# ViT tower: weights fetched two rows to a partition in one transfer, patches fetched in 1536-byte pieces to match

## The chip, the cores and the metric

One Trainium2 chip, all 8 of its cores. The 64 images are shared out, 8 to a core, but each core also needs keys and values of all 64, so every core reads the whole weight arrays and all patches. The metric is the device time of the slowest core in microseconds.

## The reference

```python
# x: (64, 3, 128, 128) -> 64 patches (n) of 768 features for each of 64 images (b)
flat = x.reshape(b_, 3, ND, P, ND, P).transpose(0, 2, 4, 1, 3, 5).reshape(b_, N, INF)
q = einsum('bnf,nfd->bnd', flat, Wq) + bq          # Wq, Wk, Wv: (64, 768, 192), one matrix a patch
k = einsum('bnf,nfd->bnd', flat, Wk) + bk
v = einsum('bnf,nfd->bnd', flat, Wv) + bv
scores = einsum('bnd,cnd->nbc', q, k) / sqrt(192)  # images attend to images, patch by patch
attn = einsum('nbc,cnd->bnd', softmax(scores), v)
att = layernorm(attn) * ln_g + ln_b + flat @ p1_w + p1_b
h = ((((att @ w0 + b0) @ w1 + b1) @ w2 + b2) @ w3 + b3) @ w4 + b4
h = softmax(h + att @ p2_w + p2_b, axis=2)
h = concatenate([cls_tok, h], axis=1)              # 65 tokens
h = h + state_space_scan(layernorm(h))             # 192 x 16 states, over the tokens, then Wout
h = h + int8_ffn(layernorm(h))
```

## The kernel before, in words

All arithmetic is float32 but for small pieces in bf16. The five matrices w0 to w4 and p1_w are first multiplied together on TensorE (`fold_all`, L447): the patches' part of the result is `pf`, 768 x 192, made from `p1t` (p1_w transposed, 96 partitions x 1536) by 12 products, two for each of six blocks of 128 features.

Then come 32 pairs of patches (`NPAIR`). For a pair n the keys and queries of both patches are computed by `kq(n, part)` (L490), the values by `values(n, part)` (L515), each summed over six blocks of 128 features (`KT`). The weights of a pair stand in one of three slots of `ring`: first wkq (keys and queries side by side), then wv. The patches stand in `xring`, three slots of two pairs. A partition holds one feature of each block: in HBM `wkq[n, i]` and `wv[n, i]` are the two halves (blocks 0 to 2, blocks 3 to 5), 128 rows each, a row being one partition's 9216 bytes (wkq) or 4608 bytes (wv); `x[i]` has 128 rows of 6144 bytes for two pairs.

Every four quarters of the pairs (`GROUP_PAIRS`, 8 pairs) form a group, whose normalisation, state-space scan and FFN are threaded as hooks between the steps of later pairs (`group_hooks`, `schedule`); the last group's work follows the last pair alone. `ORDER` is that list, and every engine walks it.

SyncE issues all large transfers, in one program (L365 to L413): fold weights, p1t, then for each pair the patches (every second pair, L390), wkq in two transfers (L401, after `kq_done` of the pair that had the slot), and wv of the pair before in two (`load_values`, L372, after `v_done`). They share one queue, first in, first out. TensorE waits for each half on a semaphore of its own: `kq_loaded[slot][half]`, `v_loaded[slot][half]`. GpSimd copies the core's own images out of `xring` (`keep_own`, L1114) after `x_loaded`.

Of the kernel before, what the change touches and what calls it, by code (L numbers as in the profile page):

```python
# [182 lines left out]
def vit_tower(nc, a, out):  # L183
    with ExitStack() as ctx:
# [125 lines left out]
        w4_loaded, w2_loaded, w1_loaded, w0_loaded, p1_loaded, wout_loaded = (  # L310
            sem(s) for s in ("w4_loaded", "w2_loaded", "w1_loaded", "w0_loaded", "p1_loaded", "wout_loaded"))
        w3_loaded = [sem(f"w3_loaded{i}") for i in range(3)]
        kq_loaded, v_loaded = ([[sem(f"{name}{s}{i}") for i in range(2)] for s in range(RING)] for name in ("kq_loaded", "v_loaded"))
        x_loaded = [sem(f"x_loaded{i}") for i in range(XRING)]
        bv_loaded = [sem(f"bv_loaded{i}") for i in range(2)]
        stored = sem("stored")
# [47 lines left out]

        @block.sync  # L365
        def _(sp):
            def load_values(n):
                if n >= RING:
                    sp.wait_ge(v_done, n - RING + 1)
                at = (n % RING * 3 + 2) * PIECE  # L370
                for i in range(2):
                    sp.dma_start(ring[:, at + i * PIECE // 2:at + (i + 1) * PIECE // 2],  # L372
                                 a["wv"][n, i]).then_inc(v_loaded[n % RING][i], 16)

            sp.dma_start(w4, a["w4"]).then_inc(w4_loaded, 16)
            for i in range(3):
                chunks = slice(2 * i, 2 * i + 2)
                sp.dma_start(w3t[:, chunks, :], a["w3t"][:, chunks, :]).then_inc(w3_loaded[i], 16)
            sp.dma_start(w2t, a["w2t"]).then_inc(w2_loaded, 16)
            sp.dma_start(w1t, a["w1t"]).then_inc(w1_loaded, 16)  # L380
            sp.dma_start(w0t, a["w0t"]).then_inc(w0_loaded, 16)
            sp.dma_start(p1t, a["p1t"]).then_inc(p1_loaded, 16)
            for n in range(NPAIR + 1):
                if n < NPAIR and n % 2 == 0:
                    i = n // 2
                    slot = 2 * (i % XRING)
                    if i >= XRING:
                        sp.wait_ge(v_done, n - 2 * XRING + 2)
                        sp.wait_ge(x_kept, n - 2 * XRING + 2)
                    sp.dma_start(xring[:, slot:slot + 2, :, :, :].rearrange("p n k e c -> p (n k e c)"),  # L390
                                 a["x"][i]).then_inc(x_loaded[i % XRING], 16)
                if n == NPAIR - 1:
                    load_values(n - 1)
                if n < NPAIR:
                    if n == RING - 1:
                        sp.wait_ge(fold_ps, KT)
                    elif n >= RING:
                        sp.wait_ge(kq_done, n - RING + 1)
                    for i in range(2):
                        at = ((n % RING) * 3 + i) * PIECE  # L400
                        sp.dma_start(ring[:, at:at + PIECE], a["wkq"][n, i]).then_inc(kq_loaded[n % RING][i], 16)  # L401
                if n not in (0, RING, NPAIR - 1):
                    load_values(n - 1)
                if n == RING - 1:
                    sp.wait_ge(fold_ps, 3 * KT)
                    sp.dma_start(wout[:, :, :], a["wout"]).then_inc(wout_loaded, 16)
                    sp.wait_ge(weff_ps, 1)
                    load_values(n)
                if n < NPAIR and n == GROUP_OF[n].p0:
                    g = GROUP_OF[n]  # L410
                    if g.g > 2:
                        sp.wait_ge(attn_ready, g.g - 2)
                    sp.dma_start(bv_ring[0:g.M, g.g % 2, :],  # L413
                                 a["bv"][OWN * (g.t0 - 1):OWN * (g.t0 - 1) + g.M, :]).then_inc(bv_loaded[g.g % 2], 16)

        @block.tensor
        def _(pe):
# [29 lines left out]
            def fold_all():  # L447
# [30 lines left out]
                last.then_inc(crow_ps, 1)  # L478
                for i in range(KT):
                    pe.wait_ge(fold_copied, 3 * KT + i - 1)  # L480
                    for h in range(2):
                        last = mm(ps_w[i % 2][:, 0:D], p1t[:, h, i * 128:(i + 1) * 128], weff[:, h, :], h == 0, h == 1)
                    last.then_inc(fold_ps, 1)
                pe.wait_ge(consts_ready, 4)
                pe.wait_ge(gw_raw, 1)
# [4 lines left out]
            def kq(n, part):  # L490

                if part == 0:
                    pe.wait_ge(x_loaded[n // 2 % XRING], 16 * (n // 2 // XRING + 1))
                    pe.wait_ge(psum_zero, 4)
                    if n:
                        pe.wait_ge(kq_copied, n)
                chunks = range(part * KT // 2, (part + 1) * KT // 2) if n == NPAIR - 1 else range(KT) if part == 2 else ()
                if part < 2:
                    pe.wait_ge(kq_loaded[n % RING][part], 16 * (n // RING + 1))
                    for k in range(part * KT // 2, (part + 1) * KT // 2):  # L500
                        for e in range(2):
                            mm(ps_kq[64 * e:64 * e + NB, 0:D], xring[:, n % (2 * XRING), k, e, :], weights(n, k, e)[0],
# [12 lines left out]
            def values(n, part):  # L515
                if part == 0 and n:
                    pe.wait_ge(v_copied, n)
                for k in ((0, 1, 2), (3,), (4, 5))[part] if n == NPAIR - 1 else (2 * part, 2 * part + 1):
                    if k % (KT // 2) == 0:
                        pe.wait_ge(v_loaded[n % RING][k // (KT // 2)], 16 * (n // RING + 1))  # L520
                    for e in range(2):
                        last = mm(ps_v[64 * e:64 * e + NB, 0:D], xring[:, n % (2 * XRING), k, e, :], weights(n, k, e)[2],
                                  k == 0, k == KT - 1)
# [562 lines left out]
        def _(pool):  # L1086
# [27 lines left out]
            def keep_own(n):  # L1114
# [1 line left out]
                g = GROUP_OF[n]  # L1116
                j = n - g.p0
                if n % 2 == 0:
                    pool.wait_ge(x_loaded[n // 2 % XRING], 16 * (n // 2 // XRING + 1))
                if n == 0:  # L1120
                    pool.wait_ge(fold_ps, 4 * KT)
                if g.g > 2 and n == g.p0:
# [99 lines left out]
```

## Time and profile before

| | |
|---|---|
| median of 3 runs | 472.91 us (472.40 to 473.12) |
| the profiled execution | 476.41 us, span of its slowest core (core 0) 474.9 us |
| spans of the eight cores | 469.9 to 474.9 us |
| TensorE products, weight loads | busy 392.0 us (83%), 292.8 us (62%) |
| VectorE, ScalarE, GpSimd | 135.2, 106.8, 25.4 us |
| main DMA queue | 22576 packets, 137.44 MB |
| chain that ended last | DMA 39%, PE 38%, SyncE's issue 7%, VectorE 7% |

A packet is one run of bytes that a DMA engine moves; the 4-byte ones close a transfer on an engine. GB/s is what all 16 DMA engines of the core moved, and their share is the time in which they had a packet in hand: a share of 100% at a low rate means slow packets, not missing ones. A packet is booked where it starts, so shares of short stretches can pass 100%. The chain follows each wait back to what ended it; in it stand for the most part the waits for wkq and TensorE's own work.

### The profile page before, as it was taken

The page shows a single profiled execution, that of the slowest core. Times are in us where ns is not written, and L with a number is a line of the kernel's source. Part 1 is how long each engine was busy: PE and PEld are TensorE (multiplying, and loading weights), DVE is VectorE, ACT ScalarE, POOL GpSimd, SP SyncE. Part 2 cuts the span into 40 slices and gives each one's busy share as a digit, 9 for nine tenths or more (in the row PEclk, how much of TensorE's full clock was granted, in tenths as well). Part 3 has the DMA queues.
Part 4 walks back from the last instruction along what each step waited for, and adds up shares of the span by engine and source line. Part 5 has one row for each costly group of instructions (what it writes and reads, how often), then busy time and mean ns, then how long its engine had stood idle before and what let it go on. Part 6 is the DMA issues. An engine that isn't in the chain of part 4 may idle for free.

```text
span 474.9 us, 10965 instructions; the slowest of 8 cores (469.9 to 474.9 us)
## 1 busy us (share of the span) xinstructions
PE 392.0 (83%) x4520; PEld 292.8 (62%) x4520; DVE 135.2 (28%) x384; ACT 106.8 (22%) x356; POOL 25.4 (5%) x94
## 2 busy tenths in 40 slices
PE   0979999698986879998668989997589899987494
PEld 0979977466654557776435767765357577755372
DVE  4000011013220237520001457300013492101394
ACT  1021111014201144121001353111013431111450
POOL 0000000010000100010010100100101001100000
PEclk9989999899997998999778899999789899999558
DMA  7999999999999999999999999999999999980000
GB/s 196 271 326 329 321 336 330 325 332 332 332 330 330 337 326 338 329 332 334 333 325 332 338 328 340 330 332 331 327 332 331 345 335 333 329 285 25 1 1 8
DMA packets 23862, 139.22 MB, mean 293 GB/s; under 512 B 2867, under 2 KB 4166, under 8 KB 15238
## 3 DMA queue, kind: packets, MB, share of 16 engines
q1 hardware_dynamic: 22576, 137.44, 87.7%
q10 hardware_dynamic: 1238, 1.09, 1.0%
q8 instruction: 37, 0.61, 0.5%
q14 instruction: 11, 0.09, 0.1%
HBM read 138.12 MB, written 0.40 MB: 292 GB/s over the span
## 4 chain that ended last, share of the span: by engine, by line
DMA 39%; PE 38%; SPq 7%; DVE 7%; issue 3%; ACT 3%; POOL 2%; ACTq 1%; POOLq 0%; DVEq 0%
DMA ring<-in_wkq 33%; PE ps_w L419 13%; PE ps_kq L419 9%; PE ps_o L419 7%; DMA bffn_bc<-in_bffn 5%; PE ps_v L419 5%; SPq L401 3%; SPq L413 2%; DVE work L1018 2%; ACT d_stack L803 2%; PE ps_mix L419 2%; SPq L372 2%; PE ps_att L419 1%; DVE work L1026 1%; PE ps_att L533 1%
## 5 line engine op out<-in xcount | busy, mean ns | idle before, releaser
L419 PE MATMUL ps_kq<-ring,xring 128*8 128x96 f32 (+1 forms) x2304 | 124.3, 298 | 35.5 <-DMA ring<-in_wkq 35.2
L419 PEld LDWEIGHTS ps_kq<-ring,xring 128*8 128x8 f32 (+1 forms) x2304 | 93.4, 114 | 54.7 <-issue 47.8
L419 PE MATMUL ps_v<-ring,xring 128*64 128x192 f32 x768 | 85.1, 343 | 2.0 <-DMA ring<-in_wv 1.3
L419 PEld LDWEIGHTS ps_v<-ring,xring 128*64 128x64 f32 x768 | 47.5, 138 | 25.8 <-issue 18.8
L922 DVE TENSOR_TENSOR kT_sb<-ps_att,p 96x256 f32<-96x256 f32 x32 | 13.4, 420 | 165.7 <-PE ps_att L533 165.7
L419 PE MATMUL ps_o<-wout,work 128*128 128x192 f32 (+1 forms) x240 | 44.1, 348 | 1.9 <-DVE work L1026 1.7
L813 ACT ACTIVATE work<-ps_w,neglam 128x128 f32<-128x128 f32 (+1 forms) x120 | 32.4, 347 | 35.3 <-DVE work L1010 35.3
L419 PEld LDWEIGHTS ps_o<-wout,work 128*128 128x128 f32 (+1 forms) x240 | 34.0, 179 | 5.8 <-DVE work L1026 4.3
L1018 DVE TENSOR_TENSOR_SCAN work<-work 128x544 f32<-128x544 f32 (+3 forms) x35 | 33.3, 952 | 0.0
L754 ACT ACTIVATE prob<-ps_att,smax 40x64 f32<-40x64 f32 x32 | 9.9, 308 | 84.6 <-DVE smax L933 84.6
L765 ACT ACTIVATE probT<-ps_att 128x16 f32<-128x16 f32 x32 | 5.9, 183 | 100.6 <-PE ps_att L419 100.6
L1010 DVE TENSOR_TENSOR work<-ps_w,bc_rep 128x512 f32<-128x512 f32 (+3 forms) x35 | 18.0, 515 | 23.0 <-PE ps_w L419 23.0
L419 PE MATMUL ps_w<-ring 128*128 128x192 f32 x72 | 14.4, 371 | 12.1 <-DMA ring<-in_w3t 12.1
L743 ACT ACTIVATE kq_sb<-ps_kq 128x288 f32<-128x288 f32 x32 | 13.1, 411 | 40.2 <-PE ps_kq L419 40.2
L419 PEld LDWEIGHTS ps_w<-ring 128*128 128x128 f32 x72 | 14.2, 223 | 12.1 <-issue 12.1
L419 PE MATMUL ps_w<-d_stack,stack_spread 96*128 96x128 bf16 (+1 forms) x120 | 13.0, 232 | 10.3 <-ACT d_stack L803 9.9
L419 PE MATMUL ps_mix<-v_sb,probT 128*32 128x193 f32 x64 | 17.3, 354 | 1.7 <-ACT v_sb L749 1.3
L419 PEld LDWEIGHTS ps_w<-d_stack,stack_spread 96*128 96x128 bf16 x120 | 8.3, 108 | 16.6 <-issue 15.9
L1026 DVE TENSOR_TENSOR work<-work,bc_rep 128x512 f32<-128x512 f32 (+3 forms) x35 | 18.3, 523 | 0.3
L1124 POOL COPY xown<-xring 128x96 f32<-128x96 f32 x32 | 7.6, 269 | 197.6 <-DMA xring<-in_x 132.1
L533 PE MATMUL ps_att<-ident,kq_sb 128*96 128x128 f32 x96 | 17.1, 286 | 0.5 <-ACT kq_sb L743 0.5
L419 PE MATMUL ps_att<-kT_sb,qT_sb 96*8 96x64 f32 x256 | 13.0, 220 | 2.3 <-issue 1.6
(144 smaller groups left out, 324.0 us busy)
## 6 DMA issues: line engine op xcount, KB each, us to landing
ring<-in_wkq SPq DMA_DIRECT2D x64, 1152.0 KB, 27.3
ring<-in_wv SPq DMA_DIRECT2D x64, 576.0 KB, 27.1
xring<-in_x SPq DMA_DIRECT2D x16, 768.0 KB, 28.0
ring<-in_w3t SPq DMA_DIRECT2D x3, 768.0 KB, 12.6
work<-in_w2t SPq DMA_DIRECT2D x1, 2304.0 KB, 23.7
wout<-in_w1t SPq DMA_DIRECT2D x1, 2304.0 KB, 30.2
wout<-in_wout SPq DMA_DIRECT2D x1, 2304.0 KB, 24.8
ring<-in_w SPq DMA_DIRECT2D x1, 576.0 KB, 6.4
```

What stands on the lines that cost most here:

```text
L372: sp.dma_start(ring[:, at + i * PIECE // 2:at + (i + 1) * PIECE // 2], a["wv"][n, i]).then_inc(v_loaded[n % RING][i], 16)
L401: sp.dma_start(ring[:, at:at + PIECE], a["wkq"][n, i]).then_inc(kq_loaded[n % RING][i], 16)
L413: sp.dma_start(bv_ring[0:g.M, g.g % 2, :], a["bv"][OWN * (g.t0 - 1):OWN * (g.t0 - 1) + g.M, :]).then_inc(bv_loaded[g.g % 2], 16)
L419: return nc.tensor.matmul(o, l, r, start=start, stop=stop, skip_group_check=True)
L533: last = nc.tensor.transpose(ps_att[0:DH, i * 128:(i + 1) * 128], kq_sb[:, i * DH:(i + 1) * DH], ident[:, :])
L743: fn(kq_sb[:, :], ps_kq[:, 0:D + DH], ACT.Copy).wait_op(kq_done, n + 1, "sem-ge").then_inc(kq_copied, 1)
L754: fn(prob[:, :], ps_att[0:SR, SCORE], ACT.Exp, scale=ATT_SCALE, bias=smax[:, 1:2]).wait_op(score_bias, n + 1, "sem-ge").then_inc(weighed, 1)
L813: last = fn(segments(a_buf, g, j, j + 1)[:, :, 1:], ps_w[i % 3][:, (j - j0) * g.M:(j - j0 + 1) * g.M].rearrange("p (b t) -> p b t", t=g.T) ...
L922: v.tensor_tensor(kT_sb[:, :, :, :].rearrange("p h e c -> p (h e) c"), ps_att[0:DH, 0:256].rearrange("p (i c) -> p i c", c=NB), bk[:, n, : ...
L1010: v.tensor_tensor(in_tiles(segments(db_buf, g, j0, j1)[:, :, 1:]), rep, b, ALU.mult).wait_op(rep_ps, g.b0 + i + 1, "sem-ge").then_inc(inpu ...
L1018: v.tensor_tensor_scan(h_buf[:, j0 * w:j1 * w], a_buf[:, j0 * w:j1 * w], db_buf[:, j0 * w:j1 * w], 0.0, ALU.mult, ALU.add).wait_op(decay_r ...
L1026: v.tensor_tensor(y_buf[:, j0 * g.M:j1 * g.M].rearrange("p (j b t) -> p j b t", t=g.T, b=OWN), in_tiles(segments(h_buf, g, j0, j1)[:, :, 1 ...
```

## The change

A partition now holds two neighbouring features in place of one from each half of the blocks: partition 64h + q takes rows 2q and 2q + 1 of half h. In HBM the two rows lie side by side, so wkq of a pair is one transfer of 128 runs of 18432 bytes, and wv one of 128 runs of 9216 bytes. The last pair is still fetched in two transfers, now the left and the right half of the wide rows, with semaphores of their own (`kq_rest_loaded`, `v_rest_loaded`). For the products to add up the same features, the patches must lie likewise: each load of two pairs becomes four transfers, one for each half of the partitions and each pair, with two runs of 1536 bytes for each of 64 partitions. And `pf` is made with its rows in that order: 24 products of 64 columns, which take every second column of `p1t`. TensorE waits once for a pair's wkq and once for its wv; for the patches TensorE and GpSimd wait for 64 in place of 16.

```diff
@@ -310,7 +310,8 @@
         w4_loaded, w2_loaded, w1_loaded, w0_loaded, p1_loaded, wout_loaded = (
             sem(s) for s in ("w4_loaded", "w2_loaded", "w1_loaded", "w0_loaded", "p1_loaded", "wout_loaded"))
         w3_loaded = [sem(f"w3_loaded{i}") for i in range(3)]
-        kq_loaded, v_loaded = ([[sem(f"{name}{s}{i}") for i in range(2)] for s in range(RING)] for name in ("kq_loaded", "v_loaded"))
+        kq_loaded, v_loaded = ([sem(f"{name}{s}") for s in range(RING)] for name in ("kq_loaded", "v_loaded"))
+        kq_rest_loaded, v_rest_loaded = sem("kq_rest_loaded"), sem("v_rest_loaded")
         x_loaded = [sem(f"x_loaded{i}") for i in range(XRING)]
         bv_loaded = [sem(f"bv_loaded{i}") for i in range(2)]
         stored = sem("stored")
@@ -364,13 +365,21 @@
 
         @block.sync
         def _(sp):
+            def load_two_rows(n, source, dst, loaded, rest_loaded):
+
+                wide = source[n].rearrange("h (q r) c -> (h q) (r c)", r=2)
+                if n < NPAIR - 1:
+                    sp.dma_start(dst, wide).then_inc(loaded, 16)
+                else:
+                    half = dst.shape[-1] // 2
+                    sp.dma_start(dst[:, 0:half], wide[:, 0:half]).then_inc(loaded, 16)
+                    sp.dma_start(dst[:, half:2 * half], wide[:, half:2 * half]).then_inc(rest_loaded, 16)
+
             def load_values(n):
                 if n >= RING:
                     sp.wait_ge(v_done, n - RING + 1)
                 at = (n % RING * 3 + 2) * PIECE
-                for i in range(2):
-                    sp.dma_start(ring[:, at + i * PIECE // 2:at + (i + 1) * PIECE // 2],
-                                 a["wv"][n, i]).then_inc(v_loaded[n % RING][i], 16)
+                load_two_rows(n, a["wv"], ring[:, at:at + PIECE], v_loaded[n % RING], v_rest_loaded)
 
             sp.dma_start(w4, a["w4"]).then_inc(w4_loaded, 16)
             for i in range(3):
@@ -387,8 +396,11 @@
                     if i >= XRING:
                         sp.wait_ge(v_done, n - 2 * XRING + 2)
                         sp.wait_ge(x_kept, n - 2 * XRING + 2)
-                    sp.dma_start(xring[:, slot:slot + 2, :, :, :].rearrange("p n k e c -> p (n k e c)"),
-                                 a["x"][i]).then_inc(x_loaded[i % XRING], 16)
+                    for h in range(2):
+                        for j in range(2):
+                            sp.dma_start(
+                                xring[64 * h:64 * (h + 1), slot + j, :, :, :].rearrange("q (r k) e c -> q r (k e c)", r=2),
+                                a["x"][i].rearrange("(q r) (n h c) -> h n q r c", r=2, n=2, h=2)[h, j]).then_inc(x_loaded[i % XRING], 16)
                 if n == NPAIR - 1:
                     load_values(n - 1)
                 if n < NPAIR:
@@ -396,9 +408,8 @@
                         sp.wait_ge(fold_ps, KT)
                     elif n >= RING:
                         sp.wait_ge(kq_done, n - RING + 1)
-                    for i in range(2):
-                        at = ((n % RING) * 3 + i) * PIECE
-                        sp.dma_start(ring[:, at:at + PIECE], a["wkq"][n, i]).then_inc(kq_loaded[n % RING][i], 16)
+                    at = n % RING * 3 * PIECE
+                    load_two_rows(n, a["wkq"], ring[:, at:at + 2 * PIECE], kq_loaded[n % RING], kq_rest_loaded)
                 if n not in (0, RING, NPAIR - 1):
                     load_values(n - 1)
                 if n == RING - 1:
@@ -478,8 +489,11 @@
                 last.then_inc(crow_ps, 1)
                 for i in range(KT):
                     pe.wait_ge(fold_copied, 3 * KT + i - 1)
-                    for h in range(2):
-                        last = mm(ps_w[i % 2][:, 0:D], p1t[:, h, i * 128:(i + 1) * 128], weff[:, h, :], h == 0, h == 1)
+                    row, k = divmod(i, KT // 2)
+                    for side in range(2):
+                        at = (side * KT // 2 + k) * 128 + row
+                        for h in range(2):
+                            last = mm(ps_w[i % 2][64 * side:64 * (side + 1), 0:D], p1t[:, h, at:at + 127:2], weff[:, h, :], h == 0, h == 1)
                     last.then_inc(fold_ps, 1)
                 pe.wait_ge(consts_ready, 4)
                 pe.wait_ge(gw_raw, 1)
@@ -490,13 +504,16 @@
             def kq(n, part):
 
                 if part == 0:
-                    pe.wait_ge(x_loaded[n // 2 % XRING], 16 * (n // 2 // XRING + 1))
+                    pe.wait_ge(x_loaded[n // 2 % XRING], 64 * (n // 2 // XRING + 1))
                     pe.wait_ge(psum_zero, 4)
                     if n:
                         pe.wait_ge(kq_copied, n)
                 chunks = range(part * KT // 2, (part + 1) * KT // 2) if n == NPAIR - 1 else range(KT) if part == 2 else ()
                 if part < 2:
-                    pe.wait_ge(kq_loaded[n % RING][part], 16 * (n // RING + 1))
+                    if part == 0:
+                        pe.wait_ge(kq_loaded[n % RING], 16 * (n // RING + 1))
+                    elif n == NPAIR - 1:
+                        pe.wait_ge(kq_rest_loaded, 16)
                     for k in range(part * KT // 2, (part + 1) * KT // 2):
                         for e in range(2):
                             mm(ps_kq[64 * e:64 * e + NB, 0:D], xring[:, n % (2 * XRING), k, e, :], weights(n, k, e)[0],
@@ -516,8 +533,10 @@
                 if part == 0 and n:
                     pe.wait_ge(v_copied, n)
                 for k in ((0, 1, 2), (3,), (4, 5))[part] if n == NPAIR - 1 else (2 * part, 2 * part + 1):
-                    if k % (KT // 2) == 0:
-                        pe.wait_ge(v_loaded[n % RING][k // (KT // 2)], 16 * (n // RING + 1))
+                    if k == 0:
+                        pe.wait_ge(v_loaded[n % RING], 16 * (n // RING + 1))
+                    elif k == KT // 2 and n == NPAIR - 1:
+                        pe.wait_ge(v_rest_loaded, 16)
                     for e in range(2):
                         last = mm(ps_v[64 * e:64 * e + NB, 0:D], xring[:, n % (2 * XRING), k, e, :], weights(n, k, e)[2],
                                   k == 0, k == KT - 1)
@@ -1116,7 +1135,7 @@
                 g = GROUP_OF[n]
                 j = n - g.p0
                 if n % 2 == 0:
-                    pool.wait_ge(x_loaded[n // 2 % XRING], 16 * (n // 2 // XRING + 1))
+                    pool.wait_ge(x_loaded[n // 2 % XRING], 64 * (n // 2 // XRING + 1))
                 if n == 0:
                     pool.wait_ge(fold_ps, 4 * KT)
                 if g.g > 2 and n == g.p0:
```

SyncE's program, two pairs out of the steady part, before. `in_x` is the patches, `in_wkq` and `in_wv` the weights; the shape is partitions x elements.

```order
L390 DMA xring<-in_x 128x1536 [waits v_done,x_kept]
L401 DMA ring<-in_wkq 128x2304 [waits kq_done]
L401 DMA ring<-in_wkq 128x2304
L372 DMA ring<-in_wv 128x1152 [waits v_done]
L372 DMA ring<-in_wv 128x1152
L401 DMA ring<-in_wkq 128x2304 [waits kq_done]
L401 DMA ring<-in_wkq 128x2304
L372 DMA ring<-in_wv 128x1152 [waits v_done]
L372 DMA ring<-in_wv 128x1152
```

The same two pairs on SyncE with the change.

```order
L401 DMA xring<-in_x 64x2x384 [waits v_done,x_kept]
L401 DMA xring<-in_x 64x2x384 x3
L372 DMA ring<-in_wkq 128x4608 [waits kq_done]
L372 DMA ring<-in_wv 128x2304 [waits v_done]
L372 DMA ring<-in_wkq 128x4608 [waits kq_done]
L372 DMA ring<-in_wv 128x2304 [waits v_done]
```

Nine transfers became eight, with the waits in the same order.

TensorE at the start of a pair, before: the end of the values of the pair before (`ps_v`), keys (`ps_kq<-ring,xring 64x192`), queries (`8x96`).

```order
L419 MATMUL ps_v<-ring,xring 64x192 x4
L419 MATMUL ps_kq<-ring,xring 64x192 [waits x_loaded1,psum_zero,kq_copied,kq_loaded00]
L419 MATMUL ps_kq<-ring,xring 64x192 x5
L419 MATMUL ps_kq<-ring,xring 64x192 [waits kq_loaded01]
L419 MATMUL ps_kq<-ring,xring 64x192 x5
L419 MATMUL ps_att<-pick,prob 64x16 [waits weighed]
L419 MATMUL ps_att<-pick,prob 64x16
L419 MATMUL ps_kq<-ring,xring 8x96 x24
```

The same place on TensorE with the change.

```order
L430 MATMUL ps_v<-ring,xring 64x192 x4
L430 MATMUL ps_kq<-ring,xring 64x192 [waits x_loaded1,psum_zero,kq_copied,kq_loaded0]
L430 MATMUL ps_kq<-ring,xring 64x192 x11
L430 MATMUL ps_att<-pick,prob 64x16 [waits weighed]
L430 MATMUL ps_att<-pick,prob 64x16
L430 MATMUL ps_kq<-ring,xring 8x96 x24
```

The second wait is gone, and the first now stands for the whole of the pair's wkq; the order of the products is the same.

## Rows read from the trace of the kernel before

**Rows 1.** Page: the span in 40 slices, DMA share in tenths and rate

```profile
DMA  7999999999999999999999999999999999980000
GB/s 196 271 326 329 321 336 330 325 332 332 332 330 330 337 326 338 329 332 334 333 325 332 338 328 340 330 332 331 327 332 331 345 335 333 329 285 25 1 1 8
```

**Rows 2.** DMA view, 100 to 425 us: packets, MB, share of 16 engines

```profile
DMA packets 18578, 107.87 MB, mean 332 GB/s; under 512 B 2047, under 2 KB 2823, under 8 KB 11653
...
q1 hardware_dynamic: 18117, 107.03, 98.8%
```

**Rows 3.** Windows of core 0: length, busy time by engine, clock, DMA share, GB/s

```profile
150.00:200.00 50.00, 45.18 (x510) 32.36 (x507) 23.13 (x51) 16.44 (x53) 2.42 (x8) 0.93 1.00 335
...
425.00:440.00 15.00, 11.94 (x143) 7.39 (x143) 2.61 (x9) 2.32 (x9) 0.74 (x2) 1.00 0.13 53
```

**Rows 4.** Waits of the engines, then those of SyncE: total us, times, longest

```profile
PE ps_kq L419 <- DMA ring<-in_wkq: 35.2, 25, 2.7
...
SPq L398 <- PE ps_kq L419: 74.9, 21, 8.7
SPq L369 <- PE ps_v L419: 69.5, 18, 7.3
```

**Rows 5.** Issue to landing: wkq, wv, then p1t (KB, us)

```profile
DMA to landing us min/median/max: 17.3/27.3/41.0
...
DMA to landing us min/median/max: 15.9/27.1/33.2
...
xown<-in_p1t SPq DMA_DIRECT2D x1, 576.0 KB, 33.6
```

**Rows 6.** DMA view, 10 to 30 us: the small queue

```profile
q10 hardware_dynamic: 428, 0.27, 7.2%
```

**Rows 7.** DMA view, 20 to 28 us: the main queue in the fold weights

```profile
q1 hardware_dynamic: 155, 2.56, 96.5%
```

**Rows 8.** Timeline of SyncE: start, us, the issue of p1t

```profile
6.24 0.71 SPq L382 DMA_DIRECT2D xown<-in_p1t  x1
```

**Rows 9.** Windows of core 7 around p1t

```profile
31.00:36.00 5.00, 5.00 (x33) 5.00 (x32) 0.00 (x0) 0.66 (x2) 0.00 (x0) 1.00 1.01 241
36.00:41.00 5.00, 5.00 (x39) 4.29 (x38) 0.00 (x0) 0.99 (x3) 0.00 (x0) 1.00 1.02 385
```

**Rows 10.** Windows 31:46 of cores 0 to 7; 100:425 of core 7

```profile
31.00:46.00 15.00, 15.00 (x90) 14.29 (x89) 0.00 (x0) 1.98 (x6) 0.00 (x0) 0.89 1.01 322
...
31.00:46.00 15.00, 15.00 (x94) 14.29 (x94) 0.00 (x0) 1.98 (x6) 0.00 (x0) 0.94 1.00 315
...
31.00:46.00 15.00, 15.00 (x95) 14.29 (x95) 0.00 (x0) 2.31 (x7) 0.00 (x0) 0.95 1.01 331
...
31.00:46.00 15.00, 15.00 (x88) 14.03 (x84) 0.14 (x1) 1.99 (x6) 0.00 (x0) 0.84 1.00 305
...
31.00:46.00 15.00, 15.00 (x100) 14.29 (x99) 0.00 (x0) 2.60 (x8) 0.00 (x0) 1.00 1.02 329
...
31.00:46.00 15.00, 15.00 (x94) 14.29 (x93) 0.00 (x0) 1.99 (x6) 0.00 (x0) 0.94 1.00 318
...
31.00:46.00 15.00, 15.00 (x89) 14.30 (x88) 0.00 (x0) 1.98 (x6) 0.00 (x0) 0.88 0.98 326
...
31.00:46.00 15.00, 15.00 (x101) 14.29 (x100) 0.00 (x0) 2.32 (x7) 0.00 (x0) 1.00 1.03 321
100.00:425.00 325.00, 283.49 (x3564) 201.22 (x3563) 98.64 (x283) 78.84 (x270) 19.02 (x64) 0.93 1.00 331
```

**Rows 11.** Timelines: p1t products, passes with 64 columns, issue of pair 3

```profile
62.75 4.38 PE L419 MATMUL ps_w<-p,xown 96*128 96x192 f32 x24
...
167.22 0.87 PE L419 MATMUL ps_v<-ring,xring 128*64 128x192 f32 x8
...
71.09 1.10 SPq L401 DMA_DIRECT2D ring<-in_wkq  x2
```

**Rows 12.** Page: the main DMA queue over the whole span

```profile
q1 hardware_dynamic: 22576, 137.44, 87.7%
```

## The prediction

> **What bounds the kernel now.** I read the page's 40 slices first, then the DMA queue, then who waits for whom. In the slices the 16 DMA engines are busy from the second slice to the 36th and then stop; the rate stays near 330 GB/s in all of them after the fourth [rows 1]. From 100 to 425 us the share is 100% at 332 GB/s [rows 2]. What follows the last byte is a tail of group work, some 40 us, that the change doesn't touch: 425 to 440 us moves 53 GB/s, the last three slices 8 or less [rows 1, 3]. TensorE works beside the stream, 45.18 of 50 us in a stretch with a scan [rows 3]. Its largest wait is for the weight transfers, 35.2 us in 25 pieces, while SyncE waits 144 us in all for TensorE to free slots [rows 4]. That looks as if TensorE held up the transfers, but the time from issue to landing tells otherwise: 27 us in the median and never under 15.9 us for the weights [rows 5]. A pair moves 2.36 + 1.18 + 0.39 = 3.93 MB, 11.8 us at 332 GB/s, so at the worst more than a pair's time of bytes lies ahead of a new transfer. The stream is never empty; each microsecond that it grows or shrinks moves the end by one, if nothing else changes.
>
> **The weights.** For 31 of 32 pairs four transfers become two, and 512 packets (one run of a row each) become 256: 31 x 256 = 7936 packets fewer, at the same bytes. What a packet costs beyond its bytes is bounded from two rows. From 10 to 30 us the small queue moved 428 packets of 0.27 MB in 7.2% of 16 engines x 20 us, 53.8 ns for one of 631 bytes; the main queue from 100 to 425 us took 98.8% x 325 x 16 / 18117 = 283.6 ns for 5908 bytes [rows 2, 6]. The line through the two is 0.0435 ns a byte and 26 ns a packet (4-byte closing packets count in both), so the upper bound of the gain is 7936 x 26 / 16 = 13 us. The lower bound comes from the fold weights, whose rows are 18 KB as the new ones are: from 20 to 28 us 155 packets of 2.56 MB took 96.5%, 797 ns for 16.5 KB, that is 20.7 bytes a ns against 20.8 in the long stretch [rows 2, 7]. By that row wider packets gain nothing. For wkq, whose packets become those of that row, I take 0. For wv (4.6 to 9.2 KB, 3968 packets fewer), which lies between the two rows, I take half of 26 ns: -3.2 us. Bounds -13 and 0; taken **-3 us**.
>
> **The patches.** Each of the 16 loads of 768 KB becomes four, each into 64 partitions, in pieces of 1536 bytes: 32 packets for each engine in place of 8. Two costs are possible.
> The first is 6144 packets more, 0 to 26 ns each by the same two rows, 0 to 10 us.
> The second is where they land. No load of before goes to 64 partitions, but one goes to 96: p1t, 0.59 MB, issued at 6.24 us and landed 33.6 us later; 128-partition loads lie ahead of it and behind it [rows 5, 8]. From 31 to 36 us, with p1t in flight, the engines of core 7 are busy (101%), yet they move 241 GB/s; from 36 to 41 us they move 385 [rows 9]. Over 31 to 46 us the eight cores move between 305 and 331 GB/s, 321 in the mean, against 331 to 332 in the long stretch [rows 2, 10]. The shortfall is 10.6 x 15 us = 159 KB or 0.48 us in the mean; 1.2 us on core 3, nothing on core 2. So a transfer to part of the partitions keeps engines busy longer, and part of the loss is made good by engines that stand elsewhere in the queue. All patches are 12.58 MB, 21.3 times p1t: 0 to 25.6 us, 10.2 us at the mean price. I take the mean price, **+10 us**: half the partitions should be worse than three quarters, while in the long stretch more of the other engines stand in weights and can use what is left; I have no row that says which wins. The packets' own cost lies inside this slower passage and I add nothing for it; without that cover it is up to 10 us.
> The Trainium skill speaks against such a split: "SBUF — State Buffer", section "Door 1: The DMA port swizzle", has a load to partitions 0 to 63 reach half of the 16 ports, measured at 196 GB/s against 328 for all 128 with 1 MiB, and the section "Can I just issue two DMAs to hit both halves?" says that a second load to the other half doesn't mend it. By those figures 12.58 MB would take 64.2 in place of 38.4 us, an estimate of +26 us; the rows above agree in sign, at a lower mean price.
>
> **What else moves.** *TensorE's wait.* Parts 0 and 1 of kq had a wait each; now part 0 waits for all of the pair's wkq. Where TensorE rides behind the stream it starts up to 1.18 MB, 3.6 us, later, and everything behind it in its order (value products, scans, the release of the slot) starts later. It frees slot n for pair n+3; at 15.9 us from issue to landing that is covered [rows 5]: 0. If that cover were gone, up to 3.6 us for a pair. The last pair keeps two halves, so the tail sees the old waits: 0.
> *The fold.* 12 products of p1t become 24 with 64 columns out. A float32 product stands as two passes in the trace: the 24 of before take 4.4 us from 62.75 us on, and passes with 64 columns out run 8 in 0.87 us, so 48 take 5.2 us [rows 11]. TensorE is 1 to 4 us later at its first pair (the second if they run no faster than those of before), and the issue of pair 3 at 71.09 us moves with it; the engines stay busy then, and the shortest landing time still covers it: 0.
> *SyncE.* 48 issues more for the patches, 62 fewer for the weights; the issues come out of its 144 us of waiting [rows 4]: 0. *GpSimd* waits for 64 in place of 16 of the same semaphore for its copies out of x, which nobody but TensorE's own-image products and the slot's release wait for: 0.
>
> **The sum.** -3 + 10 = +7 us. The profiled execution took 476.41 us with a span of 474.9, 1.5 us outside it; it would go to 483.4. It lies 3.5 us over the median of the runs, 472.91, to which I apply the same sum: **480 us**. About 0.2%, 0.9 us, is what a measurement can tell here.
>
> **The rivals.**
> 1. *Packet cost alone decides* (it ends faster). If ports don't matter and each packet costs its 26 ns, 1792 packets fewer in all are worth 2.9 us: 470.0 us. For it: the line of two queues; against: the 16.5 KB row and p1t's stretch. It turns at the point where a half load costs 0.18 us more than a full one. Chance 0.17.
> 2. *The loss is hidden in a shared limit.* Eight cores move 331 to 332 GB/s alike [rows 2, 10], and core 7 gets 385 after its slow stretch [rows 9]; if something behind the engines sets 332 GB/s, bytes alone count and the time is 473 us. Against it: the shortfall over 15 us is not made good. Chance 0.16. The Trainium skill ("HBM Reference", "Specifications") gives a core about 358 GB/s when both of a pair stream; 332 lies below that.
> 3. *The patches pay in full.* At core 3's price +25.6 - 3 gives 495.5 us; the slowest core counts, and all engines of a core, hence its partner too, may meet the patches together. For it: every patch packet is in a half load, and core 3; against: cores 2 and 4. It covers from about +13 us up. Chance 0.22. The estimate from the skill's page above belongs here.
> 4. *The stream runs dry.* Later slots, or TensorE 3.6 us late at all 31 pairs, 112 us at most; a quarter of it is 500 us. Against it: the landing times. Chance 0.03.
> 5. *The transfers don't change on the wire*: wide rows cut again into the old runs would leave +10 us alone, 483 us. The fold's 18 KB rows show 16.5 KB in the mean per packet [rows 7], so they stay whole. Chance 0.02.
>
> The forecast (+1 to +13 us) has 0.40. Slower by over 0.2%: 0.40 + 0.22 + 0.03 + 0.02, and 0.03 of rival 2, is 0.70; same is 0.12, all of rival 2; faster is rival 1 and the last 0.01 of rival 2, 0.18. The range runs from rival 1's 470 to rival 3's 496; of the chance, a tenth is left out at each end.
>
> **What would show it.** The packet count of the main queue falls from 22576 by 7936, rises by 6144, and loses 14 transfers' 16 closing packets each, to about 20560 [rows 12]; its rate from 100 to 425 us falls from 332 to about 326 GB/s (7 of some 390 us of stream) with the share still near 100%; the last transfer lands some 7 us later, and the tail behind it is as long as now. Waits of TensorE for wkq are fewer and longer. A rate of 333 or more would say that I was wrong about the partitions; a DMA share well under 98% that rival 4 is right; 315 or less that the patches pay in full.

## The result, and the profile after

The changed kernel takes 507.82 us (median of 4 runs, 506.30 to 509.09); the kernel before, on the same chip, 473.01 us (472.40 to 473.80). The ratio is 1.071, 95% interval 1.068 to 1.074: 34.8 us slower, where 7 us were forecast and the range ended at 496. The profiled run took 509.09 us with a span of 507.5, 32.6 us more than the span before. From the page of the changed kernel, in the order of [rows 1] and [rows 12]: DMA share and rate in 40 slices, the main queue, the chain by engine.

```profile
DMA  7999999999999999999999999999999999830000
GB/s 211 281 281 324 267 344 320 292 332 309 339 292 335 295 341 279 342 253 356 254 363 245 370 255 351 258 365 274 371 284 361 302 332 291 333 152 5 1 1 8
...
q1 hardware_dynamic: 20560, 137.44, 87.1%
...
DMA 50%; PE 37%; DVE 5%; ACT 3%; issue 3%; POOL 1%; ACTq 1%; POOLq 0%; SPq 0%; DVEq 0%
```

The flat 330 GB/s of before has become a saw: slices of 245 to 260 alternate with slices of 350 to 370. A slice is 12.7 us and a load of patches comes once in two pairs, so the dips have the patches' period. The engines have work all the time, and DMA's part of the chain rose from 39% to 50%. The DMA view from 100 to 425 us of the slowest core says the same [rows 2]:

```profile
DMA packets 15516, 102.07 MB, mean 314 GB/s; under 512 B 1714, under 2 KB 8886, under 8 KB 8886
...
q1 hardware_dynamic: 15193, 101.36, 100.3%
```

332 GB/s have become 314 at a full share. In the same stretch the eight cores move 314 to 329 GB/s, 322 in the mean, so they no longer go alike, and their ends show it (span and mean clock of each core):

```profile
core 0: 487.7 us, clock 0.886
core 1: 479.8 us, clock 0.897
core 2: 485.9 us, clock 0.896
core 3: 502.7 us, clock 0.889
core 4: 496.7 us, clock 0.895
core 5: 507.5 us, clock 0.888
core 6: 477.4 us, clock 0.906
core 7: 487.5 us, clock 0.905
```

The mean of these spans is 490.6 us; before it was 472.2 with all eight between 469.9 and 474.9. So 18.4 of the 32.6 us stand in the mean, and 14.2 in the distance of the slowest core from it (2.7 us before, 16.9 now). In the four runs the last is core 5, 3, 5 and 3; core 6 ends at 477.4 us in one and at 502.4 us in another.

The waits of TensorE and of SyncE, in the order of [rows 4], and issue to landing of wkq and wv [rows 5]:

```profile
PE ps_kq L430 <- DMA ring<-in_wkq: 59.9, 19, 10.5
...
SPq L410 <- PE ps_kq L430: 132.8, 27, 9.6
SPq L380 <- PE ps_v L430: 124.6, 27, 8.2
```

```profile
DMA to landing us min/median/max: 19.8/32.0/38.8
...
DMA to landing us min/median/max: 17.0/30.2/36.4
```

TensorE's waits for wkq are fewer and longer, as forecast (19 in place of 25, the longest 10.5 us), and no transfer lands in less than 17 us, so the stream never ran dry.

The end of the stream on core 5 (length, busy time of PE, PEld, DVE, ACT, POOL, clock, DMA share, GB/s):

```profile
440.00:445.00 5.00, 0.82 (x10) 0.43 (x8) 0.36 (x2) 0.64 (x2) 1.37 (x4) 0.87 0.99 408
445.00:450.00 5.00, 4.38 (x19) 3.67 (x20) 0.00 (x0) 0.00 (x0) 0.00 (x0) 0.50 0.61 252
450.00:455.00 5.00, 5.00 (x83) 3.77 (x82) 0.00 (x0) 0.82 (x3) 0.00 (x0) 0.95 0.14 55
455.00:460.00 5.00, 4.37 (x49) 2.82 (x47) 0.88 (x4) 0.82 (x3) 0.00 (x0) 1.00 0.05 20
```

And the timeline of TensorE there (start, us, what; in brackets the idle time ahead of it and its releaser):

```profile
445.62 2.19 PE L430 MATMUL ps_kq<-ring,xring 128*64 128x192 f32 x12 [4.80 <-DMA ring<-in_wkq]
...
451.25 1.20 PE L430 MATMUL ps_kq<-ring,xring 128*64 128x192 f32 x12
...
460.74 1.76 PE L430 MATMUL ps_kq<-ring,xring 128*64 128x192 f32 x36
...
467.08 0.87 PE L430 MATMUL ps_v<-ring,xring 128*64 128x192 f32 x8
```

TensorE waits 4.80 us for the last pair but one and is behind from there: the last pair's wkq (460.74) waits for nothing. Behind that wait its granted clock is 0.50, the lower of its two levels (1.2 and 2.4 GHz), and the twelve products at 445.62 take 2.19 us where twelve of the same kind take 1.20 at 451.25. Of the 16 engines most are done by 450 us; a share of 0.05, about one engine, goes on. From the end of the last values (467.95 us) to the end of the span it is 39.6 us. Before, the same groups read:

```profile
427.61 1.81 PE L419 MATMUL ps_kq<-ring,xring 128*64 128x192 f32 x36 [0.58 <-DMA ring<-in_wkq]
430.38 1.81 PE L419 MATMUL ps_kq<-ring,xring 128*64 128x192 f32 x36 [0.64 <-DMA ring<-in_wkq]
...
434.71 0.87 PE L419 MATMUL ps_v<-ring,xring 128*64 128x192 f32 x8
```

There the last wkq came just in time, and the rest took 474.9 - 435.58 = 39.3 us. The tail is as long as it was; everything is lost ahead of it.

The trace also records each packet's start, size and duration, and these records give the two parts of that loss. On the slowest core the last weight packet ends 26.3 us later than before (432.6 to 458.9), and the last values end 9.1 us behind it in place of 3.0. So of 32.6 us the stream has 26.3, TensorE's work behind it 6.1 and the tail 0.3.

With the packets' durations summed and shared over 16 engines, as a mean of the eight cores, the 2048 packets of the patches stood for 37 us before, and their 8192 packets for 60 us now (117 ns for 1536 bytes); all weights, those of the fold included, for 357 us in place of 364. Net +16.5 us of engine time; the last weight packet ends 14.1 us later in the mean of the cores (429.8 to 443.9).

### The profile page after: what moved, and what is told of

Same layout as the page of the kernel before. It is cut to its first block, busy times and chain, and to the rows that moved or that the text cites. A ratio compares the mean times of both kernels' runs of the same rounds, so it can differ in the third digit from the quotient of the medians.

```text
span 507.5 us, 10937 instructions; the slowest of 8 cores (477.4 to 507.5 us)
## 1 busy us (share of the span) xinstructions
PE 404.8 (80%) x4544; PEld 301.0 (59%) x4544; DVE 135.2 (27%) x384; ACT 107.0 (21%) x356; POOL 25.5 (5%) x94
## 3 DMA queue, kind: packets, MB, share of 16 engines
q1 hardware_dynamic: 20560, 137.44, 87.1%
## 4 chain that ended last, share of the span: by engine, by line
DMA 50%; PE 37%; DVE 5%; ACT 3%; issue 3%; POOL 1%; ACTq 1%; POOLq 0%; SPq 0%; DVEq 0%
DMA ring<-in_wkq 45%; PE ps_kq L430 12%; PE ps_w L430 12%; PE ps_o L430 5%; DMA bffn_bc<-in_bffn 5%; PE ps_v L430 3%; PE ps_mix L430 3%; DVE work L1037 2%; ACT d_stack L822 2%; DVE work L1045 1%; PE ps_att L430 1%; PE ps_w L606 1%; ACTq L745 1%; PE ps_att L552 0%; POOL rstd L1117 0%
## 5 line engine op out<-in xcount | busy, mean ns | idle before, releaser
L430 PE MATMUL ps_kq<-ring,xring 128*8 128x96 f32 (+1 forms) x2304 | 133.6, 303 | 60.1 <-DMA ring<-in_wkq 59.9
L430 PEld LDWEIGHTS ps_kq<-ring,xring 128*8 128x8 f32 (+1 forms) x2304 | 98.8, 117 | 82.0 <-issue 72.1
L430 PE MATMUL ps_w<-d_stack,stack_spread 96*128 96x128 bf16 (+1 forms) x120 | 12.6, 226 | 8.8 <-ACT d_stack L822 8.4
L430 PE MATMUL ps_mix<-v_sb,probT 128*32 128x193 f32 x64 | 15.9, 330 | 1.7 <-ACT v_sb L768 1.3
L552 PEld LDWEIGHTS ps_att<-ident,kq_sb 128*96 128x96 f32 x96 | 9.0, 126 | 10.4 <-issue 8.5
```

The source lines that it names most:

```text
L430: return nc.tensor.matmul(o, l, r, start=start, stop=stop, skip_group_check=True)
L552: last = nc.tensor.transpose(ps_att[0:DH, i * 128:(i + 1) * 128], kq_sb[:, i * DH:(i + 1) * DH], ident[:, :])
```

## The experiments

Three things in the change could make patches dear: smaller pieces, transfers that go to half of the partitions, and TensorE's single wait. One experiment has each alone, and a fourth has the wide weights and their single wait without the first two. Ratios are to the kernel before on the same chip, with 95% intervals, and differences in us are between the medians, unless the text says that they go by the ratio; where no other is named, the edit is to the kernel before.

**Pieces of 1536 bytes, all 128 partitions.** Four transfers for a load, as in the change, each to all partitions (the semaphore's counts go to 64).

```diff
+for h in range(2):
+    for j in range(2):
+        sp.dma_start(xring[:, slot + j, 3 * h:3 * h + 3, :, :].rearrange("p k e c -> p (k e c)"),
+                     a["x"][i].rearrange("p (n h c) -> h n p c", n=2, h=2)[h, j]) ...
```

> The kernel before, with one part of the change alone: the patches in pieces of 1536 bytes, four transfers for a load, but each into all 128 partitions (three of the six feature blocks of one pair). Theory A (the half of the partitions is what costs): a patch packet stays near 72 to 85 ns, the rate from 100 to 425 us near 330 GB/s, time 472 to 478 us. Theory B (the small pieces cost, wherever they land): packets near 116 ns as in the changed kernel, time 495 to 510 us. Theory C (the wide weights and their single wait cost): as before, 473 us.

473.19 us, 1.005 (1.003 to 1.007): +2.4 us by the ratio, 3.1 between the medians. A 1536-byte packet takes 79 ns here, 117 in the change.

**Halves, whole rows.** Two transfers for a load, partitions 0 to 63 and 64 to 127, rows of 6144 bytes as before.

```diff
+for h in range(2):
+    part = slice(64 * h, 64 * (h + 1))
+    sp.dma_start(xring[part, slot:slot + 2, :, :, :] ..., a["x"][i][part]) ...
```

> The kernel before, with the other half of the patches' change alone: whole rows of 6144 bytes, in two transfers of 64 partitions each. Theory A (the half of the partitions costs): a 6144-byte packet goes from about 290 to about 450 ns, the cores spread apart as in the changed kernel, time 490 to 508 us. Theory B (small pieces cost): 473 us. Theory C (wide weights and their wait): 473 us.

505.99 us, 1.076 (1.068 to 1.084): +35.9 us, the whole loss by itself. Page and DMA view from 100 to 425 us:

```profile
GB/s 234 270 269 296 277 331 317 268 359 259 358 299 348 293 362 289 360 264 364 275 356 286 348 281 355 262 346 293 333 296 358 291 337 278 283 257 21 1 1 8
```

```profile
DMA packets 17773, 103.11 MB, mean 317 GB/s; under 512 B 2150, under 2 KB 2798, under 8 KB 11071
```

The saw is there, with the old weights, pieces and waits. Spans go from 482.2 to 502.4 us.

**Wide weights, whole patches.** The change, but the array of patches lies in the new order before the launch, so that a load is one transfer of 128 rows again.

```diff
+patches = patches.reshape(NPAIR // 2, 64, 2, 2, 2, KT // 2, 2, NB).transpose(0, 4, 1, 3, 2, 5, 6, 7)
```

> The changed kernel with its wide weights, single waits and order of features, but the patches laid out by the host in that order, so that a load is one transfer of 128 rows of 6144 bytes again. Theories A and B: the whole loss is gone, 467 to 475 us; the wide weight packets alone are worth 0 to 6 us. Theory C: 495 us or more, with waits for wkq as in the changed kernel.

469.96 us, 1.000 (0.998 to 1.003). The loss is gone, but the gain of the weights doesn't show either, though the last weight packet ends 9 us earlier in the mean of the cores than in the profile before (420.6 us; that profile lay 3.5 us over its median), and 5 us earlier than in the next run, on the same chip with the old packets (425.9). The last values end 5.4 us behind that packet in the mean, 2.9 before. The 24 products of the fold are in this kernel too; no cost of theirs shows within the interval.

**One wait.** TensorE waits for both halves of a pair's weights at once, but for the last pair.

```diff
+elif part == 0:
+    for i in range(2):
+        pe.wait_ge(kq_loaded[n % RING][i], 16 * (n // RING + 1))
```

> The kernel before, with TensorE waiting for both halves of wkq ahead of a pair's first key product and for both halves of wv ahead of its first value product, in all pairs but the last; transfers unchanged. Theories A and B: within 0.5%, 471 to 476 us, since the slots come free in time. Theory C: most of the loss, 490 us or more.

473.89 us, 1.006 (1.004 to 1.009): +2.9 us by the ratio (3.8 between the medians), where I had 0. The wait of TensorE [rows 4] has become

```profile
PE ps_kq L419 <- DMA ring<-in_wkq: 32.5, 11, 6.1
```

about the same sum in 11 pieces. At the end of the stream the work that used to be done between two halves is still to do, and part of it goes slowly: behind the last wait, of 3.13 us, the granted clock from 410 to 415 us is 0.66, where before it was 1.00 all through the end of the stream, with waits of at most 1.3 us.

```profile
411.68 2.19 PE L419 MATMUL ps_kq<-ring,xring 128*64 128x192 f32 x12 [3.13 <-DMA ring<-in_wkq]
```

**Late halves.** The kernel of wide weights and whole patches, with the last four pairs in two transfers and two waits, in place of the last one.

```diff
+LATE = 4
 ...
-if n < NPAIR - 1:
+if n < NPAIR - LATE:
```

> The wide weights with patches laid out by the host, and the last four pairs instead of the last one fetched in two transfers with a wait each. If the single wait costs at the end of the stream, where TensorE still has a backlog when the last bytes land, and the wide packets do shorten the stream: 464 to 468 us, 0.5 to 1.2% under the kernel before on this chip (470.1 us), with the stream's end as early as with wide weights throughout. If the single wait costs all along the stream: 469 to 471 us, no difference.

467.28 us, 0.9935 (0.9915 to 0.9954). This beats both kernels by a small, clear step: -2.7 us (-3.1 by the ratio) is what the wide weights are worth when the end of the stream keeps its finer waits. The stream ends where it did with one wait (421.5 us in the mean of the cores, 420.6 there), but the last values end 2.9 us behind it again, and not 5.4. The last wkq is waited for again:

```profile
421.76 1.81 PE L428 MATMUL ps_kq<-ring,xring 128*64 128x192 f32 x36 [0.60 <-DMA ring<-in_wkq]
```

The next five ask what it is in half the partitions that costs: their number, their place, or the moment.

**The middle half first.** Partitions 32 to 95, then 0 to 31, then 96 to 127.

```diff
+for p0, p1 in ((32, 96), (0, 32), (96, 128)):
+    sp.dma_start(xring[p0:p1, slot:slot + 2, :, :, :] ..., a["x"][i][p0:p1]) ...
```

> The kernel before, patches in whole rows, in three transfers: partitions 32 to 95, then 0 to 31, then 96 to 127. Theory A1 (what counts is which partitions a transfer covers: below 64 or from 64 up alone is slow, a span that takes half of each is not): half of the bytes go in the free middle transfer, so a 6144-byte packet comes between 290 and 404 ns, near 345, and the time near 487 us. Theory A2 (any transfer to fewer than 128 partitions is slow): as in the two halves, 400 ns or more and 500 to 512 us.

478.62 us, 1.017 (1.014 to 1.020): +8.6 us, a quarter of the halves' loss, with half of the bytes still in one-sided transfers. The packets came as A1 had them, 347 ns in the mean; the time is at neither forecast. In the order of their start, the first 64 packets of a load take 311 ns and the last 64 take 358, where both take 289 and 288 before: the middle half is nearly free, and the quarters pay.

**Every other partition.** Two transfers for a load, the even partitions and the odd ones.

```diff
+part = slice(h, 128, 2)
```

> The kernel before, patches in whole rows, in two transfers of 64 partitions: the even ones, then the odd ones. Theory A1 as a matter of reach (each transfer covers both sides of partition 64, so all places are reached): 470 to 478 us, packets near 290 ns. Theory A3 (engines that write to the same neighbourhood at the same moment slow each other, and with 4 of 64 listed partitions to an engine two engines still meet): packets 350 to 400 ns, 490 to 505 us.

470.56 us, 1.001 (0.999 to 1.003). Transfers of 64 partitions with the same packets as in the halves, and they cost nothing:

```profile
GB/s 200 228 305 331 318 343 338 341 339 344 319 341 336 335 346 336 335 321 353 333 335 323 334 344 348 335 332 336 334 340 339 343 335 333 336 358 56 1 1 8
```

No saw. The number of partitions isn't it; their place is, and by the middle half it is the side of partition 64 on which they lie. (The rows that a transfer reads lie apart here too, in place of together; the run with the change's own reads, below, leaves that out.)

**Every second load in halves.** The even loads go in two transfers to all partitions, the odd ones in halves.

```diff
+if i % 2:
+    sp.dma_start(xring[part, slot:slot + 2, :, :, :] ..., a["x"][i][part]) ...
+else:
+    sp.dma_start(xring[:, slot + h, :, :, :] ..., a["x"][i].rearrange("p (n c) -> n p c", n=2)[h]) ...
```

> The kernel before with every second load of patches in two halves of 64 partitions (whole rows), the others in two transfers of all 128 partitions, one for each pair. If the loss is a price for each half load, half of that with all loads in halves: 35.9 / 2 = 18 us, 488 us. If it needs the patches of the two cores of a pair or of all engines to meet in a row, less than a third, under 482 us.

486.91 us, 1.035 (1.033 to 1.038): +16.9 us, half of 35.9. A load in halves costs 2.1 us among 8 and 2.2 among 16; the loss adds up load by load.

**Three quarters.** Partitions 0 to 95, then 96 to 127: the shape of p1t, from which the prediction took its price.

```diff
+for p0, p1 in ((0, 96), (96, 128)):
+    sp.dma_start(xring[p0:p1, slot:slot + 2, :, :, :] ..., a["x"][i][p0:p1]) ...
```

> The kernel before, patches in whole rows, in a transfer of 96 partitions (0 to 95), as p1t has, and one of 32 (96 to 127). The two transfers of 32 partitions of the run with the middle half cost 8.6 us in all, so one costs 4.3. If the price read off p1t (0.48 us for 0.59 MB) holds in the steady stream: 16 x 0.48 + 4.3 = 12 us, 482 us, and the prediction's step from three quarters to a half was what failed. If the price at launch was too low in itself: 488 us or more. If 96 partitions are free: 474 us.

501.59 us, 1.066 (1.059 to 1.073): +30.6 us. The DMA view, 100 to 425 us:

```profile
DMA packets 17408, 100.61 MB, mean 310 GB/s; under 512 B 2101, under 2 KB 2749, under 8 KB 10919
```

If a last quarter costs what the middle-half run allows it (8.6 us for 32 of them, 4.3 for 16), a transfer of 96 partitions costs (30.6 - 4.3) / 16 = 1.6 us. That the quarter is no dearer here isn't shown: in the order of their start the first 96 packets of a load take 407 ns and the last 32 take 398, and shared out by bytes the 96 partitions cost 1.4 us. So 1.4 to 1.6 us is an estimate; the same transfer was priced at 0.48 us from launch [rows 10].

**Halves apart.** The two halves of a load are issued one pair apart, so that weights stand between them.

```diff
+load_half(i, 1)
 ...
+if n % 2 == 1 and n < NPAIR - 1:
+    load_half((n + 1) // 2, 0)
```

> The kernel before, patches in whole rows in two halves of 64 partitions, but no longer one behind the other: the lower half is issued one pair earlier than the upper one, so that wkq and wv of a pair lie between them. If a half load has its price whatever lies beside it: as with both halves in a row, 500 to 510 us, packets near 405 ns. If the loss comes from all engines meeting the patches at once, and engines that stand in weights can use what is left when the passages are shorter (the shared limit of the prediction's second rival): 480 to 495 us, with shallower dips in the rate.

514.46 us, 1.089 (1.081 to 1.096): the worst of all, +41.0 us. The weights' 9216-byte packets take 467 ns there, 436 before and 443 in the halves. Spreading the loads gives nothing back.

**The change, even and odd.** The changed kernel with its two halves of features on even and odd partitions in place of 0 to 63 and 64 to 127: patches in four transfers and 1536-byte pieces as in the change, weights in two transfers a pair, `p1t` with its columns in that order from the start (so `fold_all` keeps its 12 products).

```diff
-xring[64 * h:64 * (h + 1), slot + j, :, :, :].rearrange("q (r k) e c -> q r (k e c)", r=2),
+xring[h:128:2, slot + j, :, :, :].rearrange("q (r k) e c -> q r (k e c)", r=2),
-sp.dma_start(dst, wide).then_inc(loaded, 16)
+for h in range(2):
+    sp.dma_start(dst[h:128:2, :], wide[h]).then_inc(loaded, 16)
```

> The changed kernel with one thing moved: the two halves of the features go to the even and the odd partitions in place of the lower and the upper 64, so every transfer into 64 partitions reaches both sides of partition 64. Weights still in 18432 and 9216 bytes, patches still in 1536-byte pieces from the old layout in HBM, two transfers of 64 partitions where the change had one of 128; the host only orders the columns of p1_w. If reach is the whole of the loss: 470 to 474 us (470.1 before on this chip, +2.4 for small pieces as measured, about 0 for wide weights with one wait). If pieces and half transfers add up to something else: 480 us or more.

473.73 us, 1.006 (1.004 to 1.009). Of 34.8 us, 2.8 are left (2.9 by the ratio); pieces +2.4, one wait +2.9 and wide rows -3.1, each by its ratio, make +2.2. The page's rates:

```profile
GB/s 201 280 308 337 323 345 344 336 337 344 322 338 331 342 336 339 343 332 334 336 331 338 337 328 352 336 327 347 334 328 343 336 342 333 335 200 1 1 1 8
```

No saw again. The patches are read from HBM in the same runs and the same order as in the change, so it is where they go that costs, and not how they are read.

**The same with late halves.** As above, the last four pairs in halves.

> The same, with the last four pairs fetched in left and right halves and a wait for each, in place of the last one alone. By the gain of 2.7 us measured for this with whole patches: 467 to 471 us. If the small pieces eat it: 470 to 473 us, the same as before.

470.44 us, 0.9995 (0.9975 to 1.0015): the single wait's cost is gone, pieces and wide rows cancel. The last values end 2.9 us behind the last weight packet in the mean of the cores, where in the run above it was 6.8.

## Why the prediction was wrong, step by step

- **What bounds the kernel**: right in the main. In every kernel here the share stays near 100%, and from the last values to the end it is 39.1 to 40.0 us on every core. But "each microsecond" of the stream moves the end only while TensorE keeps up with it: with one wait the time grew and the stream did not, and with wide weights and whole patches the stream ended earlier and the time stayed. Packets of the main queue: 20560, as forecast.
- **The weights, -3 us**: right. -2.7 us in the kernel with late halves. Between two runs on one chip, one wait and wide weights with whole patches, packets of 9216 bytes take 434 ns where two of 4608 took 446, 12 ns less and so about half of the 26; packets of 18432 bytes take 864 where two of 9216 took 860. So wkq gains nothing and wv a little, as taken.
- **The patches, +10 us: the step that failed.** The direction was right, and such transfers are slow. But not every transfer to part of the partitions is, as the run with every other partition shows, and the price was far too low. I took the mean shortfall of eight cores over 15 us around p1t, 0.48 us for 0.59 MB [rows 10], and scaled it to 12.58 MB. The loss of the halves alone is 35.9 us, 2.2 us for 0.79 MB. The three quarters say that the step from 96 to 64 partitions, which I had named as the doubt, was not the fault: in the steady stream a 96-partition transfer costs an estimated 1.4 to 1.6 us too, about three times the price that I read. Two things are missing from that price. Engine time of the patches rose by 23 us in the mean of the cores, not by 10. And the program ends with its slowest core: core 3 had paid 1.2 us for p1t and core 2 nothing [rows 10], a spread that I averaged away; after 16 loads in a row the slowest stands 16.9 us from the mean, 14.2 more than before.
- **The packets' own cost "inside this slower passage", 0**: 2.4 us alone. It can't be told apart inside the change, whose +34.8 us is no larger than the halves' +35.9.
- **TensorE's single wait, 0**: wrong by 2.9 us alone, and inside the change the last values of the slowest core fall 6.1 us further behind the stream (some of that without the single wait: in the halves, with the old waits, they end 5.1 us behind it in the mean of the cores, against 2.9 before and 7.4 in the change). I had covered it with the landing times, which hold for the slots. But a pair's first products now start only when its last bytes have landed, and at the end of the stream no later transfer covers what is left to do, and the longer wait ahead of it left TensorE at a lower clock (0.50 in the change, 0.53 with even and odd partitions, 0.66 with one wait alone, 1.00 with late halves). Halves for the last pair alone weren't enough; for the last four they were.
- **Fold, SyncE, GpSimd, 0**: right as far as the runs tell. Wide weights with whole patches hold the 24 products and come to 0.0 us, where wide rows and one wait make -0.2; the even-odd kernel holds the many issues and comes to +2.9 by the ratio where the terms make +2.2. Intervals of 2 to 3 us leave room for a microsecond.
- **The rivals.** Rival 3 (patches pay in full) was what happened; even its 25.6 us, core 3's price, was short. Rival 2 (a shared limit hides the loss) falls: with weights between the halves the loss grows. The slices of 350 to 370 GB/s between the dips make up a part only. What rival 1 counted, packets, comes to +2.4 and -3.1 us by the ratios, next to nothing in the sum, and its condition, that place doesn't matter, fails. Rival 4 falls with the share of 100%. Rival 5 falls with the packet count. Of what was to show it, the rate was the plain sign: 326 GB/s for the forecast, 315 or less for rival 3, and 314 came on the slowest core (322 in the mean of the eight).

The Trainium skill ("SBUF — State Buffer", "Door 1: The DMA port swizzle") has partitions on one side of 64 reach half of the 16 ports; the estimate by its figures, +26 us, was nearer than mine by the row. Halves and every other partition agree with it, 506.0 and 470.6 us; so does the middle half in its sign, 478.6 us. By its section "Can I just issue two DMAs to hit both halves?" a second load to the other side doesn't help, and the pairs of halves agree. But by the table of the first section partitions 0 to 95 reach all 16 ports, and those transfers were nearly as slow (501.6 us), so reach alone doesn't give the price; that two thirds of such a transfer lie on one side is a reading that fits, argued only.

What stays open: why the cores drift apart so far, and why the last one changes from run to run (no kernel had fewer cores loading in halves); why the middle half with its two quarters cost 8.6 us and not half of 35.9; and why halves that stand apart slow the weights' packets too.

## What to carry to other kernels

A transfer to part of the partitions should lie evenly on both sides of partition 64: all 128, or every other one; the lower and the upper half, or three quarters, cost about 2 us for each 0.8 MB here. A price read from one transfer at launch, averaged over cores, was a third of the steady one here, and the slowest core's (1.2 us) was still short: if possible time the shape in a run of its own. Merging transfers to save packets also merges waits; keep the finer ones where nothing comes behind.

## What the runs showed of the hardware

- 64 partitions in one transfer are free or cost 2.2 us for two of 0.39 MB, by their place alone: a 6144-byte packet takes 306 ns in the mean with every other partition, 305 before, and 404 with halves (480 packets of other loads at launch in each mean).
- Wide packets gave next to nothing above 4.6 KB: 20.4 bytes a ns at 4608 and 21.1 at 9216 (before), 21.1 at 18432 (after). Cutting packets from 6144 to 1536 bytes cost 2.4 us in 12.6 MB.
- Eight cores that load whole rows ended within 5.0 us of each other in the profile before, and within 1.4 to 9.8 us in its other runs; with all loads in transfers on one side they spread over 16 to 30 us (482.2 to 502.4 in the halves, 477.4 to 507.5 in the change).
- At the end of the stream, last waits of 4.80 us (the change), 5.18 us (even and odd) and 3.13 us (one wait) stand in stretches of 5 us with a granted clock of 0.50, 0.53 and 0.66, and twelve products behind each take 2.19 us in place of 1.20; before, with waits of at most 1.3 us, the clock there is 1.00.
